# Pre-norm attention and gated feed-forward on eight cores: projections in two PSUM banks, normalized tokens transposed by DMA, and a shared bank for lengths and denominators

## What was changed

- PSUM: the banks `pbt`, `pk2` and `pn` go. Projections use two banks, `pf[0]` and `pf[1]`, and `bank_free` looks two places back. `psc[1]` is there from the start, and the first group uses both score buffers: scores of chunk m wait for the exponential of chunk m - 2.
- Blocks 1 to 8 are transposed by DMA: SP issues four `dma_start_transpose` per block, each 128 tokens x 1024 features from `xn_tm` to `xn_fm` or `xn2_fm`, each behind its normalized tile and ahead of the load of x. PE waits for all four (`s_xd`) before a block's first product. 32 packs of eight PE transposes and 32 DVE copies go. Block 0 and the groups of stage 2 keep PE's transposes.
- `lengths` writes to `pz`, the bank of the denominators and output transposes, with waits both ways.
- The first group goes in 36 steps of two chunks instead of 68 of one.

```diff
-    pk = [pf[0], pf[1], pk2]
+    pk = pf
-    bank = lambda a, r: (before(a) + r) % 3
+    bank = lambda a, r: (before(a) + r) % 2
-    def sc_buf(m):
-        return psc[0] if m <= group_end(0) else psc[(m - 1) % 2]
+    sc_buf = lambda m: psc[(m - 1) % 2]
     def first_steps(a, r):
-        done = lambda s: int(68 * min(1.0, max(0.0, (s - 50) / (147 - 50))))
+        done = lambda s: int(36 * min(1.0, max(0.0, (s - 50) / (147 - 50))))
...
     def sp(sync):
+                if v0(a) <= r < v0(a) + 4:
+                    i, t = a + 1, r - v0(a)
+                    sync.wait_ge(s_xt, xt_n(i, t))
+                    if t == 0 and 2 <= i < NBLK:
+                        sync.wait_ge(s_pmm, pmm_n(a, v0(a) - 1) if i % 2 == 0 else pmm_n(a - 1, nt(a - 1) - 1))
+                    dst = xn_fm[:, i % 2, :, :] if i < NBLK else xn2_fm
+                    sync.dma_start_transpose(out=dst[:, :, t * 128:(t + 1) * 128], in_=xn_tm[:, t, :]).then_inc(s_xd, 16)
                 if v0(a) <= r < v0(a) + 4 and a + 2 < NBLK:
-                    t = r - v0(a)
-                    sync.wait_ge(s_xt, xt_n(a + 1, t))
                     sync.dma_start(out=xr[1][:, t, :], in_=x_blk(a + 2)[:, t, :]).then_inc(s_x[t], 16)
...
     def pe(tensor):
         def lengths(a, which):
+            if a == 2:
+                tensor.wait_ge(s_mbp, 1)
+            if closed[0] > 0:
+                tensor.wait_ge(s_rz, closed[0])
+            if closed[1] > 0:
+                tensor.wait_ge(s_x2, closed[1])
+            closed[2] = len_n(a, which)
-                    ins = tensor.matmul(pn[32 * q4:32 * q4 + 32, :], ohm[:, odd, :], sqr[:, 2 * q4 + odd, :],
+                    ins = tensor.matmul(pz[32 * q4:32 * q4 + 32, :], ohm[:, odd, :], sqr[:, 2 * q4 + odd, :],
         def bank_free(a, r):
-            if r >= 3:
-                a, r = a, r - 3
+            if r >= 2:
+                a, r = a, r - 2
         def scores(g, hp, c):
-            if g == 0:
-                if m > 1:
-                    tensor.wait_ge(s_exp, m - 1)
-            else:
+            if m > 2:
                 tensor.wait_ge(s_exp, m - 2)
         def denominators(n):
+            if n < 8:
+                tensor.wait_ge(s_xf, closed[2])
+                closed[0] = n + 1
         def out_transposes(n):
+            if n < 8:
+                tensor.wait_ge(s_xf, closed[2])
+                closed[1] = n + 1
-        more = attention(0, 1)
+        more = attention(0, 2)
-            tensor.wait_ge(s_xf, tr_n(a, 3))
+            if a == 0:
+                tensor.wait_ge(s_xf, tr_n(0, 3))
+            else:
+                tensor.wait_ge(s_xd, 64 * a)
-                if v0(a) + 3 <= r < v0(a) + 7:
-                    t = r - v0(a) - 3
-                    tensor.wait_ge(s_xf, tr_n(a + 1, t) - 1)
-                    ln_transposes(a + 1, t, xn_tm, pbt)
...
     def dve(vector):
-            vector.tensor_reduce(dst, pn[:], AX.X, ALU.max).then_inc(s_xf, 1)
+            vector.tensor_reduce(dst, pz[:], AX.X, ALU.max).then_inc(s_xf, 1)
-        more = attention(0, 1)
+        more = attention(0, 2)
-                if v0(a) + 3 <= r < v0(a) + 7:
-                    t = r - v0(a) - 3
-                    ln_copy(i, t, xn_fm[:, i % 2, :, :] if i < NBLK else xn2_fm, pbt)
```

More of the change, by code:

```diff
@@ L139, in _build @@
     s_xt, s_tr, s_xf = sem("s_xt"), sem("s_tr"), sem("s_xf")
+    s_xd = sem("s_xd")
     s_pmm, s_kev, s_qev, s_vev = sem("s_pmm"), sem("s_kev"), sem("s_qev"), sem("s_vev")
@@ L170, in _build @@
     pmm_n = lambda a, r: before(a) + r + 1
-    bank = lambda a, r: (before(a) + r) % 3
-    tr0 = lambda i: 5 * min(i, NBLK) + min(i, NBLK) // 2 + 4 * max(i - NBLK, 0)
-    tr_n = lambda i, t: tr0(i) + t + 1
-    len_n = lambda a, which: tr0(a) + 4 + which + 1
+    bank = lambda a, r: (before(a) + r) % 2
+    tr_n = lambda i, t: t + 1 if i == 0 else 4 + NBLK + NGRP + 4 * (i - NBLK - 1) + t + 1
+    len_n = lambda a, which: 4 + a + a // 2 + which + 1
     xt_n = lambda i, t: 4 * i + t + 1
     rs_n = lambda i: i + 2
-    def sc_buf(m):
-        return psc[0] if m <= group_end(0) else psc[(m - 1) % 2]
+    sc_buf = lambda m: psc[(m - 1) % 2]
     def earlier(g, hp, c, k):
@@ L227, in first_group @@
             for hp in range(8):
-                for c in range(8):
+                for c in range(0, 8, 2):
                     if c == 2 and hp >= 1 and hp + 1 < 8:
@@ L316, in pool @@
         gp.wait_ge(s_pmm, pmm_n(NBLK - 1, nt(NBLK - 1) - 1))
-        gp.wait_ge(s_tr, tr_n(NBLK, 3))
+        gp.wait_ge(s_xd, 64 * NBLK)
         def kv_load(n):
@@ L362, in pe @@
     def pe(tensor):
+        closed = [0, 0, 0]
         def ln_transposes(i, t, xnt, bank):
@@ L382, in bank_free @@
         def bank_free(a, r):
-            if r >= 3:
-                a, r = a, r - 3
+            if r >= 2:
+                a, r = a, r - 2
             elif a > 0:
-                a, r = a - 1, nt(a - 1) + r - 3
+                a, r = a - 1, nt(a - 1) + r - 2
             else:
@@ L542, in attend @@
                     next(more, None)
-            tensor.wait_ge(s_xf, tr_n(NBLK + b, 3))
+            if b > 0:
+                tensor.wait_ge(s_xf, tr_n(NBLK + b, 3))
             if b == 0:
+                tensor.wait_ge(s_xd, 64 * NBLK)
                 tensor.wait_ge(s_vev, 8 * NBLK)
@@ L899, in act @@
                 elif r < v0(a) + 4:
-                    if r == v0(a):
-                        scalar.wait_ge(s_tr, tr_n(a, 3))
+                    if r == v0(a) and a == 0:
+                        scalar.wait_ge(s_tr, tr_n(0, 3))
+                    if r == v0(a) and a > 0:
+                        scalar.wait_ge(s_xd, 64 * a)
                     ln_tile(i, x_of(i), xn_tm, r - v0(a))
```

## What the kernel has to compute

```python
x = x + attn(layernorm(x))      # 16 heads of 64, causal softmax, no output projection
x = x + ffn(layernorm(x))
# attn: q, k = split(h @ Wqk + bqk); v = h @ Wv + bv; softmax(q k^T / 8, causal) @ v
# ffn:  h = silu((h w1^T) s1) * ((h w2^T) s2)          1024 -> 4096
#       h = gelu((h h1^T) sh1);  h = gelu((h h2^T) sh2)  4096 -> 4096, twice
#       (h w3^T) s3                                      4096 -> 1024
```

## Where the time went without the edit

| | |
|---|---|
| three runs | 3168.2 us median (3167.91 to 3172.14) |
| the profiled execution, its own time | 3167.4 us |
| its span, slowest core (core 4) | 3165.9 us; the eight cores 3159.7 to 3165.9 us |
| mean granted TensorE clock | 0.996 to 0.997 on every core |
| busy: PE, DVE, ACT, POOL | 3113.3, 1105.5, 1568.3, 158.8 us |
| busy in 80 to 401 us of the span: PE, DVE, ACT | 305.0, 204.7, 151.4 of 321 us |
| stage 2 begins on PE | 401.4 us |

### Profiler output for the unedited kernel

The page is one execution under the profiler, slowest core; times in us unless marked ns, Lnnn a source line. Parts: engine busy times, 40 slices in busy tenths (PEclk is TensorE's granted clock), DMA queues, the critical chain, the costliest instruction groups (busy, mean ns, idle before and its releaser), DMA issues.

```text
span 3165.9 us, 44747 instructions; the slowest of 8 cores (3159.7 to 3165.9 us)
## 1 busy us (share of the span) xinstructions
PE 3113.3 (98%) x16226; PEld 1354.0 (43%) x16226; DVE 1105.5 (35%) x1576; ACT 1568.3 (50%) x1709; POOL 158.8 (5%) x186
## 2 busy tenths in 40 slices
PE   6989999999999999999999999999999999999999
PEld 2434444444444444444444444444444444444444
DVE  3477611333333213444444214555555410000001
ACT  2454435666665236767776137777777422101010
POOL 2332300000000000000000000000000000000000
PEclk9999999999999999999999999999999999999999
DMA  9634274444445543444445643344443444444444
GB/s 193 182 100 122 81 227 140 145 160 147 147 156 177 199 148 134 159 140 140 141 141 175 207 164 128 138 158 160 134 147 119 136 162 156 148 158 147 159 146 146
DMA packets 82802, 480.23 MB, mean 152 GB/s; under 512 B 8864, under 2 KB 15264, under 8 KB 34464
## 3 DMA queue, kind: packets, MB, share of 16 engines
q1 hardware_dynamic: 60864, 396.63, 37.6%
q0 software_dynamic: 21728, 80.75, 8.6%
HBM read 454.27 MB, written 29.36 MB: 153 GB/s over the span
## 4 chain that ended last, share of the span: by engine, by line
PE 96%; DMA 2%; ACT 1%; DVE 1%; issue 1%; DVEq 0%; POOL 0%; SPq 0%; ACTq 0%; POOLq 0%
PE pf L580 57%; PE psc L559 14%; PE psc L411 5%; PE pav L429 4%; PE pf L602 3%; PE psc L602 3%; PE pf L506 2%; PE pf L521 2%; PE pk L506 1%; PE pf L514 1%; DMA k_sp<-kst 1%; PE pk L521 1%; DMA wring<-wall 0%; PE pz L442 0%; PE pk L514 0%
## 5 line engine op out<-in xcount | busy, mean ns | idle before, releaser
L580 PE MATMUL pf<-bbuf,wring 128*128 128x512 bf16 x4096 | 910.2, 379 | 0.0
L580 PE MATMUL pf<-abuf,wring 128*128 128x512 bf16 x4096 | 909.9, 379 | 0.0
L680 DVE TENSOR_TENSOR sacc<-sacc,ptb 128x1024 f32<-128x1024 f32 (+3 forms) x576 | 604.6, 1050 | 410.1 <-ACT ptb L867 370.2
L867 ACT ACTIVATE ptb<-psc,mbp 128x1024 bf16<-128x1024 f32 (+3 forms) x640 | 599.4, 983 | 193.5 <-PE psc L411 184.4
L580 PEld LDWEIGHTS pf<-abuf,wring 128*128 128x128 bf16 x4096 | 388.6, 98 | 495.5 <-issue 44.2
L580 PEld LDWEIGHTS pf<-bbuf,wring 128*128 128x128 bf16 x4096 | 388.9, 98 | 492.9 <-issue 42.2
L559 PE MATMUL psc<-xn_fm,wring 128*128 128x512 bf16 x2048 | 442.9, 379 | 1.8 <-DVE vst L791 1.1
L867 ACT ACT_TABLE_LOAD x194 | 248.9, 1283 | 164.4 <-PE psc L411 160.5
L929 ACT ACT_TABLE_LOAD x190 | 243.8, 1283 | 154.8 <-PE pf L580 152.3
L559 PEld LDWEIGHTS psc<-xn_fm,wring 128*128 128x128 bf16 x2048 | 200.2, 98 | 243.8 <-issue 2.8
L919 ACT ACTIVATE ptb<-psc,c_s 128x512 bf16<-128x512 f32 x128 | 88.0, 687 | 267.1 <-PE psc L559 267.1
(11 more groups left out here) (89 smaller groups left out, 1459.1 us busy)
## 6 DMA issues: line engine op xcount, KB each, us to landing
wring<-wall SPq DMA_DIRECT2D x352, 1024.0 KB, 5.0
xr<-x_kv SPq DMA_DIRECT2D x32, 512.0 KB, 8.8
k_sp<-kst POOLq DMA_DIRECT2D x8, 1024.0 KB, 5.1
v_sp<-vst POOLq DMA_DIRECT2D x8, 1024.0 KB, 5.9
kb<-k_sp POOLq DMA_DIRECT2D x8, 1024.0 KB, 6.9
vb<-v_sp POOLq DMA_DIRECT2D x8, 1024.0 KB, 8.0
xr<-x_kv POOLq DMA_DIRECT2D x3, 2048.0 KB, 14.0
kb<-k_sp POOLq DMA_DIRECT2D x8, 768.0 KB, 5.9
```

The costliest lines, as they stand in the source:

```text
L580: ins = tensor.matmul(pf[oc % 2][:], wt[:, ic, :], src[:, ic, :], start=(ic == 0), stop=(ic == 31))
L680: vector.tensor_tensor(sacc[:, :, aw:512], sacc[:, :, aw:512], p_[:, :, aw:512], ALU.add).then_inc(s_sac, 1)
L867: scalar.activation(halves(ptb[:, (m - 1) % NP, :])[:, :, aw:512], halves(sc_buf(m)[:])[:, :, aw:512], AF.Exp, scale=0.125, bias=mbp[:, n: ...
```

## A guess before measuring

PE was taken as the bound, 96% of the chain that ended last. Terms 25.1 + 5.1 + 4.3 + 1.7 + 3 + 1.5 - 32.5 gave +8.2 us on 3167.4, forecast 3176 us, range 3150 to 3235.

## Measured

The kernel now needs 0.88% more time.

The changed kernel took 1.0088 times as long as the one before (95% interval 1.0068 to 1.0108): +28 us of 3168, where +8 was forecast. Its profiled execution took 3196.9 us against 3167.4.

What follows compares the result with a forecast made beforehand.

Steps and rivals of the forecast that it cites:

- The likeliest case: Whole kernel: slower, mainly because PE trades old waits for waits on DVE; 3170 to 3192 us, chance 0.38.
- the 3 us for the weights: Stage 2's start: weights issued behind block 8's last tile cost nothing, or up to 3 us if not covered.
- PE transposes that go: Stage 1: 28 packs of eight PE transposes at 0.45 us each vanish, 12.6 us saved.
- waits that go: Stage 1: PE's pauses for exponentials, masks and copies of transposed tiles vanish, 14.6 us saved.
- bank pauses in the value stretches: Blocks 2 to 6: PE, with two banks, waits for DVE's vst; 25.1 us added, bounds 8 and 35.
- slow clock, net: Stage 1: slow products behind new pauses add 5.1 us (bounds 2 and 10), those behind old pauses save 5.3.
- shared `pz`: Blocks 3, 5, 6: denominators or output transposes behind lengths wait for DVE's reduction; 4.3 us added, bounds 1 and 6.
- transposed tiles late at a block's start: Block 1's value stretch: its last DMA transpose comes about 1.5 us late; elsewhere nothing.
- start (third bank, DMA): Block 1's start: one product moves behind the store wait, 1.7 us; transposes in saturated DMA add 3, bounds 0 and 5.
- The walk through DVE's and ACT's lists: Value stretches of blocks 2 to 6: operations timed in order gave PE waits of 2.2, 4.5, 7.5, 5.2 and 5.7 us.
- The third bank: Block 1's start: without it, the third product ahead of the store wait comes behind it, 1.7 us.
- rival 2: Block starts: DMA transposes late, at 4 us per tile 8 us per block, 56 in all, 3232 us; chance 0.22.

Runs made afterwards that it cites:

- the second timing: The kernel before with DMA transposes only behind blocks 3, 5 and 6, PE's elsewhere, timed again against the kernel before: 0.9976.

## Review

### Why the prediction was right in its direction and short in its size

The likeliest case held: slower, by a wait traded for another and not by transposes that are late in every block. The profiled executions differ by 29.5 us, where 8.2 were forecast; 3196.9 us lies within the range of 3150 to 3235, but beyond the forecast's own 3170 to 3192. That 3192 was added wrongly: the terms' upper bounds, 35 + 10 + 6 + 1.7 + 5 + 1.5 - 32.5, are +26.7 us, so 3195, and with the 3 us for the weights 3198. The forecast's range should have reached there. By the terms of the sum, on core 4 from the rows above:

| term | forecast | measured |
|---|---|---|
| PE transposes that go | -12.6 | -12.6: 28 packs at the forecast's price; the run with the loads of x last confirms it where nothing else changed, 1.8 us less for block 1's four |
| waits that go | -14.6 | -15.3, with 0.7 for `qn` |
| bank pauses in the value stretches | +25.1 | +23.9 (21.6 + 2.3) |
| slow clock, net | -0.2 | +3.2 (12.6 - 9.4) |
| shared `pz` | +4.3 | +8.0 |
| transposed tiles late at a block's start | +1.5 | +3.7 (core 1: 6.5) |
| start (third bank, DMA) | +4.7 | +6.3; mean over cores +10.5, core 1 +12.4 |
| stage 2's first product | 0 | +0.4 (1.5 for weights, before 1.1 for `vst`); core 1 +3.5 |
| behind it | 0 | -0.3 |
| sum | +8.2 | +17.3; core 4's span grew by 17.4 |

- **Bank pauses: right in the sum and the mechanism, with some luck in the parts.** The walk through DVE's and ACT's lists gave 25.1 us against 23.9. Blocks 2, 3 and 5 agree (2.2, 4.5 and 5.2 against 2.2, 4.9 and 5.1 us). Block 6's 5.7 came out at 3.1. Block 4's first wait of 6.31 meets the 6.2 only because 2.07 us of the same pause are booked on `pz`; the pause was 8.4. The run without the root shows the tables' part. The run with one chunk shows that the pair of chunks makes about half of PE's waits for DVE in these stretches. With two banks alone they are 2.0 us, so it takes the parts together, which the prediction had not asked.
- **Start: the step that failed most.** I costed 1 MB of transposes by its bytes at 244 GB/s, 4.3 us, and took 3, and let one product move behind the wait for the store, 1.7 us. Both halves were wrong. A transpose holds SP up to 8.8 us on core 4 when DMA is saturated, and four go one after the other in one queue; the last tile lands 5 us later than the store did on the mean core. And PE needs all four tiles before its first product, so not one but three products moved behind the wait, 5.2 us. Together that is 10.5 us on the mean core, and 8.3 of them go in the run that gives block 1 back to PE. The loads of x between the transposes are 2.3 us of it. Why a transpose holds SP so long is not shown. The third bank was taken at 1.7 us; alone it costs 3.5, and 2.2 in the run with block 1 by PE.
- **Shared `pz`: mis-sized by half.** The waits for `kn` and `qn` came out at 5.9 against 4.3. The other one, `lengths` behind `rz` (2.1 us, inside block 4's pause), I had not walked: I looked at who follows `lengths`, not at whom it follows.
- **Slow clock: mis-sized.** Net +3.2 us instead of -0.2, so the slow products cost some 8.5 us where 5.1 were put, within the bounds of 2 and 10.
- **Late tiles: rival 2 at three places.** The 3.7 to 6.5 us at the start of blocks 2 and 3 are its mechanism; loads of x in front of the fourth tile make all of it at block 2 and most at block 3. From block 4 on no block start of the changed kernel waits for tiles, so the rival as such fell: its 4 us per tile in the queue are true at the start (8.8) and wrong behind 200 us (1.2). Other versions do wait later: with transposes by DMA alone, and with steps of one chunk, block 5 waits 3.5 and 3.1 us on the mean core.
- **Cores apart: not in the sum.** All terms were made on core 4, in which the time then grew by 17.4 us; core 1, now the slowest, grew by 31.2. It has +12.4 instead of +6.3 at the start, 6.5 instead of 3.7 us for tiles, and waits 4.5 instead of 1.2 us for stage 2's first weights. These three places, at each of which PE waits for DMA, are 12 of the 14 us between them. The metric is the slowest core, and the sum was made on one that lost least.
- The Trainium skill (VectorE: DVE Perf Modes, The three transpose paths) gives 1309 ns for a 128 x 128 transpose by DMA; eight of these one after the other would be 10.5 us per tile, an estimate from that figure. Here a whole tile lands 3.0 us after its issue at the least, so eight in one DMA do not take eight times as long. The Trainium skill (VectorE: DVE Perf Modes, Rules for kernel authors) advises TensorE for a 128 x 128 transpose if it may land in PSUM. That held where DMA was busy; in quiet stretches the version with three blocks by DMA is faster, 0.9976 of the kernel before.

What stays open: what holds SP in a transpose when DMA is saturated, and how the 36 steps with two score buffers would do with `pn` kept as a bank of its own. It was not tried, since two projection banks, two score buffers, `pav` and `pz` fill PSUM; so the gain of the second score buffer is known only together with the shared bank, and that of steps of two chunks only together with both.

### What to carry to other kernels

Cost a transfer that is added to a saturated stretch by the queue it stands in (issue time, what lies in front, who needs the last of it) and on the slowest core, not by its bytes on one core. Count also the work that used to run ahead of the wait and now stands behind it. When two engines' lists come to share a bank, walk both ways round: who follows the new user, and whom it now follows. Moving work to an idle resource pays where that resource is idle: the same transposes gained 5 to 8 us in three quiet stretches and lost 8 us in one full one.

### What the runs showed of the hardware beyond what was expected

- Issuing one 256 KB transpose (128 x 1024 bf16, SBUF to SBUF) holds SP for 1.23 us at the median of a quiet stretch (at most 6.5 us, on core 0 with DMA transposes alone), and where DMA was saturated for 8.8 us on core 4 of the changed kernel, 11.8 us on its core 2, and 10.65 us on core 0 of the kernel with DMA transposes alone:

```profile
60.77 10.65 SPq L257 DMA_TRANSPOSE xn_fm<-xn_tm  x1
```

- In the changed kernel a tile took 3.0 us from issue to landing at the least, 4.7 (core 4) to 5.6 at the median of 200 to 400 us, and 23.3 at most (core 2, start).
- The 32 transposes bring many small packets: those under 512 B rise from 8864 to 42656, about 1056 for each transpose.
- With transposes by DMA in all blocks the eight cores ended further apart: 13.1 to 14.5 us over the executions of the changed kernel and 15.2 to 23.2 us with DMA transposes alone, against 4.8 to 7.2 us in the kernel before beside the latter. With blocks 1, 2 and 8 left to PE it is 6.8 to 15.8 us, with DMA only in three quiet stretches 5.9 to 6.9 us (the second timing).
